# Five of GpSimd's eight int8 casts placed behind the key norms, and TensorE's last self-attention unit placed ahead of all turned keys

## The edit

GpSimd does three casts, then the eight key norms, then the other five casts. On TensorE the last unit's weighing goes ahead of the first turned keys, and the third unit's projection goes ahead of that weighing. Nothing that is computed changes.

```diff
             g.wait_ge(d_f0, 16)
-            for c in range(N_F0):
-                cut = slice(768 * c, 768 * c + 768)
-                g.tensor_copy(W0[:, cut], raw0.bitcast(I8)[:, cut]).then_inc(f0_cvt, 1)
+
+            def first_weights(cuts):
+                for c in cuts:
+                    cut = slice(768 * c, 768 * c + 768)
+                    g.tensor_copy(W0[:, cut], raw0.bitcast(I8)[:, cut]).then_inc(f0_cvt, 1)
+
+            first_weights(range(3))
             g.wait_ge(k_rs, 1)
             for i in range(8):
                 t, q = i % 2, i // 2
                 raw = kraw[:, t, 4 * q:4 * q + 4, :]
                 g.tensor_tensor(raw, raw, krs0[:, t, 4 * q:4 * q + 4].unsqueeze(2).broadcast_to([P, 4, HD]),
                                 ALU.mult).then_inc(k_norm, 1)
+            first_weights(range(3, N_F0))
...
             turn0(3)
+            project0_self(2)
+            weigh0_self(3)
             cross_keysT0(0)
-            weigh0_self(3)
-            project0_self(2)
             cross_keysT0(1)
             project0_self(3)
```

## The computation

```python
x = _layernorm(x + _L0_attn_ref(x, Wq, Wk, Wv, Wo))        # self-attention, 16 heads of 16
x = _layernorm(x + _L0_xattn_ref(x, ctx, Wq, Wk, Wv, Wo, gq, gk))
#   k = rmsnorm(ctx @ Wk, gk); q = rmsnorm(x @ Wq, gq)      # 16 heads of 128
#   out = softmax(q k^T / sqrt(128)) (ctx @ Wv) @ Wo
x = _layernorm(x + _L0_ffn_ref(x, w_gate, w_up, w_down, ...))  # int8 weights, times a scale
...                                                          # layer 1: the same three again
```

## Baseline

| | us |
|---|---|
| median of three runs (all three) | 242.32 (241.86, 242.32, 244.51) |
| the profiled execution's own time | 242.29 |
| its span, the slowest core (core 0) | 240.5 |
| spans of cores 0 to 7 | 240.5, 240.2, 236.7, 237.8, 239.5, 237.0, 237.5, 236.7 |
| mean granted TensorE clock of cores 0 to 7 | 0.978, 0.977, 0.995, 0.984, 0.989, 0.996, 0.992, 0.993 |

### Its profile

The page is one execution under the profiler, slowest core; times in us unless marked ns, Lnnn a source line. Parts: engine busy times, 40 slices in busy tenths (PEclk is TensorE's granted clock), DMA queues, the critical chain, the costliest instruction groups (busy, mean ns, idle before and its releaser), DMA issues.

```text
span 240.5 us, 4350 instructions; the slowest of 8 cores (236.7 to 240.5 us)
## 1 busy us (share of the span) xinstructions
PE 215.4 (90%) x1758; PEld 163.9 (68%) x1763; DVE 134.9 (56%) x301; ACT 116.6 (48%) x226; POOL 52.3 (22%) x58
## 2 busy tenths in 40 slices
PE   2999994999999999999997889999999999985990
PEld 1545473786777887697574556878887888653990
DVE  1379991575778002456499787484425228644345
ACT  2032672422458211756549596626764563544452
POOL 1667089500000000000000000033430060392001
PEclk9999997799999999999999999999999999999996
DMA  6999979999129900000000000730000000000001
GB/s 188 279 308 316 343 241 278 267 319 319 48 72 319 305 8 0 0 3 1 0 3 2 3 0 0 210 157 0 0 0 3 0 3 0 4 0 0 3 0 44
DMA packets 3620, 24.32 MB, mean 101 GB/s; under 512 B 560, under 2 KB 1040, under 8 KB 2320
## 3 DMA queue, kind: packets, MB, share of 16 engines
q1 hardware_dynamic: 3600, 24.04, 31.8%
HBM read 23.77 MB, written 0.26 MB: 100 GB/s over the span
## 4 chain that ended last, share of the span: by engine, by line
PE 57%; ACT 13%; DVE 11%; DMA 10%; POOL 4%; SPq 3%; issue 2%; DVEq 0%
DMA HL<-in_f 10%; PE ps L803 7%; PE ps L520 6%; PE ps L606 6%; PE ps L568 5%; PE ps L932 4%; PE ps L1019 4%; PE ps L480 3%; PE ps L817 3%; POOL S_r L392 3%; SPq L310 3%; PE ps L981 2%; PE ps L462 2%; ACT S L1264 2%; PE ps L950 2%
## 5 line engine op out<-in xcount | busy, mean ns | idle before, releaser
L1057 ACT ACTIVATE S<-ps 128x512 f32<-128x512 f32 x36 | 21.1, 593 | 34.3 <-PE ps L454 12.2
L403 POOL TENSOR_TENSOR S_r<-S,S_r 128x1024 fp32r<-128x1024 f32 x4 | 9.6, 2399 | 125.5 <-ACT S_r L1342 125.5
L803 PE MATMUL ps<-HL_r,S_r 128*128 128x256 f32 x136 | 18.3, 283 | 1.2 <-ACT HL_r L1229 1.0
L803 PEld LDWEIGHTS ps<-HL_r,S_r 128*128 128x128 f32 x136 | 16.9, 188 | 2.1 <-issue 1.7
L520 PE MATMUL ps<-first,S 128*128 128x256 f32 x64 | 15.6, 387 | 0.3 <-ACT first L1061 0.3
L480 PE MATMUL ps<-S,VT 128*64 128x256 f32 x128 | 15.8, 387 | 0.0
L568 PEld LDWEIGHTS ps<-S 128*64 128x64 f32 x384 | 12.2, 137 | 3.9 <-issue 3.9
L932 PE MATMUL ps<-OT,S 128*128 128x256 f32 x64 | 14.5, 379 | 0.0
L606 PE MATMUL ps<-S,OT 128*128 128x256 f32 x64 | 14.4, 381 | 0.0
L568 PE MATMUL ps<-S 128*64 128x64 f32 (+1 forms) x384 | 13.9, 225 | 0.5 <-issue 0.3
L1663 DVE SCALAR_TENSOR_TENSOR OT<-ps,late,OT 128x256 f32<-128x256 f32 (+1 forms) x14 | 6.8, 483 | 12.6 <-ACT OT L1238 12.6
(11 more groups left out here) (235 smaller groups left out, 466.1 us busy)
## 6 DMA issues: line engine op xcount, KB each, us to landing
S<-in_x_q SPq DMA_DIRECT2D x2, 2048.0 KB, 19.3
S<-in_x SPq DMA_DIRECT2D x1, 3072.0 KB, 13.3
S<-in_l_o SPq DMA_DIRECT2D x1, 3072.0 KB, 18.1
S<-in_x_o SPq DMA_DIRECT2D x2, 1024.0 KB, 17.8
S<-in_l_comp SPq DMA_DIRECT2D x1, 2048.0 KB, 14.2
S<-in_f SPq DMA_DIRECT2D x1, 2048.0 KB, 9.9
S<-in_x_k SPq DMA_DIRECT2D x2, 512.0 KB, 8.1
S<-in_x_v SPq DMA_DIRECT2D x1, 1024.0 KB, 13.9
```

Source lines behind the costliest of these rows:

```text
L403: g.tensor_tensor(x1q_lo[:, :, cut], x1q_w[:, :, cut], x1q_hi[:, :, cut].bitcast(F32), ALU.subtract).then_inc(q1_wlo, 1)
L803: last = mm(ps[:, 2 + 2 * s + j % 2, 0:CN], w[s][:, k, j * P:(j + 1) * P], x[:, k, :], start=n == 0 and k == 0, stop=n == len(gu) - 1 and ...
L1057: act_(dst, bank(b), ACT.Copy).then_inc(step_free[b], 1)
```

## Forecast, written ahead of the run

Core 0, the slowest, was bound by TensorE's wait for GpSimd's key norms behind eight casts; with 4.8 us gained there and 1.2 on core 2, the slowest span near 236.2 plus 1.8 us gives 238.0 us, range 236.2 to 240.6.

## Timing with the edit

Change in run time: -1.2%.

The changed kernel took 239.56, 239.80, 240.66 and 255.67 us (median 240.23), the kernel before 241.86 to 244.51 us (median 242.14) in the same comparison. An execution with two or more cores at a mean granted clock of 0.88 or less, such as the one of 255.67 us, is called disturbed; this happened with both kernels, and every ratio leaves such executions out. The ratio is 0.9884, 95% interval 0.9834 to 0.9933: faster by 1.2%, by 0.7% at the near end of the interval. Measured again in a later comparison, the ratio was 0.9916 (0.9882 to 0.9950).

The account below looks back on a forecast made before the run.

Parts of the forecast that it names:

- The mechanism: Core 0, ahead of the queries: TensorE idles 3.67 us for GpSimd's second key norm behind eight casts; clock falls to 0.50.
- term of 0.4 us for VectorE work slowed beside GpSimd: Between last projection and first query on core 0: some 0.4 us added to the 3.6 us taken before.
- the sum: Core 0: last projection done at about 38.9 us instead of 44.1, queries from about 42.9 us, a gain of 4.8 us.
- The gain arrives at the end: From the queries to the feed-forward TensorE is nearly gapless, so the gain at the queries was expected at the end.
- the slowest of eight cores is then near 236.2 us: Whole span: core 0 falls from 240.5 to 235.7 us, core 2 from 236.7 to 235.5; slowest of eight near 236.2.
- The gain of the early cores: Core 2, which waited only 1.16 us: queries begin at about 42.7 instead of 43.93 us, a gain of 1.2 us.
- The other side: Start of queries: short waits lower the clock, first 4 us at half clock, costing about 4 us; slower by over 1%: 0.03.

## Looking back

### Why the prediction was right, and where its sum was off

**Main cause.** The gain comes from the place of the five casts: GpSimd's key norms no longer wait for them, and TensorE no longer waits for the norms. With five casts put behind the norms and TensorE left in its old order, the kernel took 239.35 us (0.9908 of before, 0.9867 to 0.9949), the same as the whole change within the intervals (0.9884 and 0.9916 in two comparisons). With TensorE's new order alone and all eight casts ahead of the norms, it took 241.83 us (0.9963).

**The mechanism, right.** The prediction said that the slowest core idled 3.67 us for the second key norm and that everything up to the queries hung on it, at a clock of 0.50. After the change, TensorE no longer waits ahead of its first turned keys, the clock is 1.00 in every core from 36 to 52 us, and the first query comes 7.16 to 7.21 us after the last turn of the self-attention's probabilities on all eight cores, where it took 7.17 to 12.50 before. For core 0, this interval on its old last turn at 35.21 gives 42.4 us; the prediction had 42.9. Its term of 0.4 us for VectorE work slowed beside GpSimd was well sized: the last step of the layer norm took 0.90 to 0.94 us, where it took 0.41 us on core 0 before.

**What the sum did not have: GpSimd still sets the start of the queries.** The prediction added the layer norm to the end of the last projection and held the norms to be out of the way. In the traces VectorE's last step of the layer norm ends 0.14 to 0.16 us after GpSimd's seventh key norm on every core after the change, and the first query follows 0.28 or 0.29 us after the eighth. With TensorE in its old order the last projection came 0.2 us later and this step ended at the same place. With all casts ahead and TensorE's new order, one core had its last projection 2.80 us after the last turn, no later than with five casts moved, and its first query still came after 8.12 us and not 7.2. That the sum came near all the same is in part luck: the norms begin as soon as ScalarE's roots are done, 1.64 to 1.69 us ahead of the last turn, so that both ways end within half a us of each other.

**The gain arrives at the end, right but for a clock drop.** The prediction took the stretch from the queries on as nearly gapless. Undisturbed cores (at a mean granted clock of 0.97 or more) took 192.7 to 193.0 us from the first query to the end before, and the same after on four of eight. The other four took 194.2 to 194.4, with the clock at 0.5 for about 3 us in the last feed-forward.

**The step that was mis-sized: that the slowest of eight cores is then near 236.2 us.** The profiled slowest core took 238.9 us, 2.7 more. The sum moved every core forward from where its own self-attention stood in the one trace of before, where the latest last turn was at 36.71 us. That is the wrong way to take a maximum: in that trace the cores with late int8 weights (casts from 30.2 us on) had early chains (last turn at 34.9 to 35.3), and only the late weights showed in the time. With that path gone the slowest core is the one whose chain starts late, and this start differs from execution to execution. After the change the last turn came at 35.01 to 37.78 us, and at up to 38.21 when the changed kernel was run again. The latest, plus 7.17, is a first query at 44.95 us, and 192.8 more is 237.7 us: 1.5 of the 2.7 us. The other 1.2 us are core 6, which had both a late chain (44.60) and the clock drop of 1.5 us.

What makes the chain late is for the most part the landing of the cross keys' weights. Two cores of the changed kernel, those with the latest and the earliest last turn:

```profile
10.36 6.09 PE L459 MATMUL ps<-S,early 128*128 128x512 f32 x8 [2.11 <-DMA S<-in_x_k]
...
37.78 0.61 PE L689 MATMUL ps<-early,S 128*128 128x128 f32 x4
```
```profile
8.45 4.80 PE L459 MATMUL ps<-S,early 128*128 128x512 f32 x8
...
35.01 0.62 PE L689 MATMUL ps<-early,S 128*128 128x128 f32 x4
```

1.9 us between the first key matmuls become 2.8 us at the last turn. Over the 56 undisturbed cores of all profiles the two go together with a correlation of 0.84. When a 414 KB load was put ahead of these weights, the keys began 0.8 to 1.2 us later, the queries 0.9 us later, and the interval between last turn and query stayed 7.17 us; this was read from four undisturbed cores, whose queries differ among themselves by 1.7 us, and the time itself could not be compared.

**The gain of the early cores, too large.** For core 2 the prediction took 1.2 us from the wait of 1.16 us. Its interval could only shrink from 7.98 to 7.17 us, by 0.8: GpSimd's norms began 0.87 us ahead of the last turn there, and without the casts they cannot begin before ScalarE's roots, 1.69 us ahead. Core 7 shows it already in the kernel before: its norms began 1.69 us ahead, it waited 0.33 us for a norm and had an interval of 7.17 us.

**The other side, not seen where it was feared.** The clock did not fall as the queries began. A drop came 170 us later and cost 1.5 us on some cores, also in kernels without the change. The whole forecast, 238.0 us, was 2.2 us below the median of 240.23 us (1.8 below that of the undisturbed executions, 239.80); 240.23 us lies in the range given.

### What to carry to other kernels

A filler job in an engine's queue (here weight casts that are needed 50 us later) should stand behind whatever another engine waits for; moving it was worth 0.9% here by itself, and moving the waiting engine's work only 0.4%. When the wait is gone, look again for what the next instruction ends with: here VectorE's last step of the layer norm ended with GpSimd's seventh key norm on 52 of 56 cores, whatever TensorE's order, and up to 0.5 us may still lie there (0.90 us against 0.41; an estimate, no run tried it). When one of two parallel paths is shortened on eight cores, take the new time from the latest start of the other path over several executions, not core by core from one trace. And a filler has a far edge too: eight casts behind the norms ran into VectorE's mask copies and lengthened the rest of the kernel by some 0.7 us, where five did not.

### What the hardware showed that was not expected

The same program on the same chip can lose its clock on one core and keep it on another. With the change, cores 3 and 7 started the last feed-forward at 216.89 and 216.86 us, after the same gaps of TensorE (0.82 or 0.83 us and 0.85 us ahead of two short bursts, 0.78 us ahead of the feed-forward); core 3 kept a clock of 1.00, and core 7 fell to 0.50 about a us into it and stayed there for more than 3 us, though TensorE was then busy without a gap. It cost 1.5 us. The Trainium skill, "TensorE: Matmul & The Clock Gate", Part 1 (the HAM clock gate), says that the moment of a transition depends on where in a free-running window the work falls and so varies between runs. The traces agree with this as far as they go: the same gaps at nearly the same time led to a drop on one core and to none on another.

VectorE's last step of the layer norm (a tensor_scalar of 128x256 in fp32) took 0.41 us when no key norm of GpSimd ran beside it and 0.70 us, 0.90 us or 1.25 us when it began 0.55, 0.75 or 1.1 us ahead of the seventh norm's end. It did not share the time with the norms: it ended 0.14 to 0.16 us after that norm did, in each case.

Two bf16 copies by VectorE of 128x128 and 128x256 took 0.71 and 0.77 us beside GpSimd's casts, and 0.20 and 0.23 us alone. The Trainium skill, "SBUF — State Buffer", section "Who interferes with whom", says that a VectorE copy in a two-port mode and a GpSimd operation hold the shared ports by turns, for a whole instruction. The added 0.5 us is less than one cast (3.91 us for five), as that rule would have it; in which mode these copies ran, no trace shows.
